# Attention scores multiplied in 32-row groups, two heads side by side, from stacks stored head by head

### What does this kernel compute?

```python
x = L0_attn_x                                   # (4, 1024, 128)
x = x + 0.5 * ffn(_layernorm(x), ...)           # 8 experts of 64, the best 2 gated, and 2 shared
x = x + attn(_layernorm(x), w_qkv, w_o, log_scale)
x = x + 0.5 * ffn(_layernorm(x), ...)
...
# attn: 16 heads of 8
qkv = (x @ w_qkv).reshape(b, n, 3, N_HEADS, D_HEAD)
theta = pos[None, None, :, None] * INV_FREQ[None, None, None, :] * scale[None, :, None, None]
q = _rotate(q, cos, sin); k = _rotate(k, cos, sin)
scores = jnp.einsum('bhqd,bhkd->bhqk', q, k) / math.sqrt(D_HEAD)
scores = jnp.where(causal[None, None], scores, -jnp.inf)
attn = jax.nn.softmax(scores, axis=-1)
out = jnp.einsum('bhqk,bhkd->bhqd', attn, v)
return out.transpose(0, 2, 1, 3).reshape(b, n, d) @ w_o
```

### What was edited?

The four DRAM tensors and the one of maxima become two, `qs_d` and `ks_d`, each stored per batch and set of four heads as 128 rows: 32 for each head, made of 8 rows high, 8 high or low, 8 low or high, and 8 rows of the maximum (queries) or of ones (keys). High parts are stored twice. A round loads two stacks of 128 rows. The padded copies and `qz` are gone: the scores of a head are a matmul over its own 32 rows, `qst[rows]` by `kst[rows]`. A score tile holds two heads, 512 columns of each, of a chunk of `CHUNKS_OF`; the chunk's two tiles hold the four heads. The value sums, the masks and the release of the slots go by chunks (`values(c)` behind the scores of tile 2c+7). The branch for large scores (`need_max`) is adapted likewise.

```diff
 RING = 3
 AHEAD = 6
-
-
-
-VALUES_AFTER = {7: [(0, 0)], 9: [(0, 1)], 11: [(1, 0), (7, 1)], 13: [(1, 1)], 15: [(2, 0), (6, 1)], 17: [(2, 1)],
-                19: [(5, 1), (3, 0)], 21: [(3, 1)], 23: [(4, 1)]}
 BEFORE = ATT_TILES - RING
 TOP = 9
 
 
+
+
+CHUNKS_OF = [
+    [(0, 0, 512, 0)],
+    [(0, 512, 512, 0)],
+    [(1, 128, 384, 0), (3, 384, 128, 384)],
+    [(2, 256, 256, 0), (6, 768, 256, 256)],
+    [(1, 512, 512, 0)],
+    [(2, 512, 512, 0)],
+    [(3, 512, 512, 0)],
+    [(4, 512, 512, 0)],
+    [(5, 640, 384, 0), (7, 896, 128, 384)],
+]
+
+DIAGONAL = {c: [at for kb, q, n, at in parts if q == 128 * kb] for c, parts in enumerate(CHUNKS_OF)
+            if any(q == 128 * kb for kb, q, n, at in parts)}
+MASKED = 2 * len(DIAGONAL)
+
+HALF_DONE = 3
+SUMMED_AFTER = {2 * c + 7: c for c in range(len(CHUNKS_OF))}
+
+
 def counted(count):
 
...
 
-def group_tiles(e):
-
-    if len(GROUPS[e]) == 2 or e == 0:
-        out = []
...
-def pieces(parts):
+def widened(parts):
 
 
 
     wide, out = [], []
-    for g, kb, at in parts:
-        q = P * kb
-        while q < SEQ:
-            n = min(SEQ - q, TILE - at % TILE)
-            more = max(0, 256 - n)
-            if more and at % TILE >= more and q >= more:
-                wide.append((g, kb, q - more, n + more, at - more))
-            else:
-                out.append((g, kb, q, n, at))
-            q, at = q + n, at + n
+    for kb, q, n, at in parts:
+        more = max(0, 256 - n)
+        if more:
+            wide.append((kb, q - more, n + more, at - more))
+        else:
+            out.append((kb, q, n, at))
     return wide + out
 
...
-        qh_d = nc.dram_tensor("qh_d", [BATCH, P, SEQ], F32)
-        ql_d = nc.dram_tensor("ql_d", [BATCH, P, SEQ], F32)
-        kh_d = nc.dram_tensor("kh_d", [BATCH, P, SEQ], F32)
-        kl_d = nc.dram_tensor("kl_d", [BATCH, P, SEQ], F32)
-        m_d = nc.dram_tensor("m_d", [BATCH, P, SEQ], F32)
+
+        qs_d = nc.dram_tensor("qs_d", [BATCH, SETS, P, SEQ], F32)
+        ks_d = nc.dram_tensor("ks_d", [BATCH, SETS, P, SEQ], F32)
         v_d = nc.dram_tensor("v_d", [ROUNDS, P, KB * 4 * 32], F32)
         o_d = nc.dram_tensor("o_d", [BATCH, P, SEQ], F32)
...
-        qz = sb("qz", [P, 2, 4, SEQ], F32R)
...
+
+        def stacked(stack, b, j):
+
+            return stack[b].rearrange("s (g r) q -> (s g) r q", r=32)[:, DH * j:DH * j + DH, :]
 
         def tok(t):
...
-                sp.dma_start(m_d[b].rearrange("p (a q) -> p a q", q=P),
-                             mrow[:, :].unsqueeze(1).to_broadcast([P, KB, P])).then_inc(zero_rows_out, 16)
+                for stack, row in ((qs_d, mrow), (ks_d, ones)):
+                    sp.dma_start(stacked(stack, b, 3).rearrange("h d (a q) -> h d a q", q=P),
+                                 row[:, :].unsqueeze(1).to_broadcast([P, KB, P])).then_inc(zero_rows_out, 16)
 
             def gates_out(S, t, p, reused):
...
-                hi_d, lo_d = (qh_d, ql_d) if kind == 0 else (kh_d, kl_d)
+                stack, his, lo = (qs_d, (0, 1), 2) if kind == 0 else (ks_d, (0, 2), 1)
                 sp.wait_ge(rot_hi, t * 2 + kind + 1)
-                sp.dma_start(hi_d[b, :, at:at + TILE], rh[:, kind, :].bitcast(F32)).then_inc(rot_out[kind], 16)
+                for j in his:
+                    sp.dma_start(stacked(stack, b, j)[:, :, at:at + TILE],
+                                 rh[:, kind, :].bitcast(F32)).then_inc(rot_out[kind], 16)
                 sp.wait_ge(rot_lo, t * 2 + kind + 1)
-                sp.dma_start(lo_d[b, :, at:at + TILE], rl[:, kind, :].bitcast(F32)).then_inc(rot_out[kind], 16)
+                sp.dma_start(stacked(stack, b, lo)[:, :, at:at + TILE],
+                             rl[:, kind, :].bitcast(F32)).then_inc(rot_out[kind], 16)
 
             def values_out(t, p, b):
                 sp.wait_ge(v_staged, t + 1)
...
-                rows = slice(32 * s, 32 * s + 32)
-                for j, (q_d, k_d) in enumerate(((qh_d, kh_d), (qh_d, kl_d), (ql_d, kh_d))):
-                    sp.dma_start(qst[32 * j:32 * j + 32, p, :].bitcast(F32), q_d[b, rows, :]).then_inc(done, 16)
-                    sp.dma_start(kst[32 * j:32 * j + 32, p, :].bitcast(F32), k_d[b, rows, :]).then_inc(done, 16)
-
-            def maxima_in(b, s, p, done):
-                sp.dma_start(qst[96:128, p, :].bitcast(F32), m_d[b, 32 * s:32 * s + 32, :]).then_inc(done, 16)
+                sp.dma_start(qst[:, p, :].bitcast(F32), qs_d[b, s]).then_inc(done, 16)
+                sp.dma_start(kst[:, p, :].bitcast(F32), ks_d[b, s]).then_inc(done, 16)
...
                 for kind in range(2):
-                    sp.wait_ge(rot_out[kind], 32 * (TILES - 2))
+                    sp.wait_ge(rot_out[kind], 48 * (TILES - 2))
                 sp.wait_ge(v_out, 16 * SETS * (TILES - 2))
-                sp.wait_ge(zero_rows_out, 16 * BATCH)
+                sp.wait_ge(zero_rows_out, 32 * BATCH)
                 for p in range(2):
                     stack_in(0, p, p, att_in[p])
-                    maxima_in(0, p, p, att_in[p])
                 for p in range(2):
                     values_in(0, p, p)
...
                 stack_in(b, s, s % 2, att_in[s % 2])
-                maxima_in(b, s, s % 2, att_in[s % 2])
                 count = sp.compute_val(round_done(n))
                 sp.wait_ge(consts_ready, 1)
...
+                pool.memset(ones[:, :], 1.0)
...
+                    pool.wait_ge(rot_out[kind], t * 48)
                 pool.tensor_tensor(out=rl[:, kind, :], in0=rot[:, kind, :], in1=rh[:, kind, :].bitcast(F32),
...
 
-            def mask(w, e, parts):
-                slot = w[1] % PROBS
-                count = pool.compute_val(w[0] + (RING + 1))
+            def mask(base, c, u):
+
+                k, starts = 2 * c + u, DIAGONAL[c]
+                count = pool.compute_val(base + (k + RING + 1))
                 pool.wait_ge(consts_ready, 1)
                 pool.wait_ge(exp_done, count)
-                first, at = parts[0][2], parts[-1][2]
-                if len(parts) == 2:
-                    blocks = pr[:, slot, :].rearrange("p (a b) -> p a b", b=P)[:, 0:KB:at // P, :]
-                    blocks = blocks[:, 0:2, :]
-                    pool.affine_select(out=blocks, in_=blocks, compare_op=ALU.is_ge, fill=0.0, base=0,
-                                       pattern=[[0, 2], [1, P]], channel_multiplier=-1).then_inc(masked, 1)
+                heads_of = pr[:, k % PROBS, :].rearrange("p (h x) -> p h x", h=2)
+                quarters = pr[:, k % PROBS, :].rearrange("p (a x) -> p a x", x=P)
+                if len(starts) == 1:
+                    parts = [heads_of[:, :, starts[0]:starts[0] + P]]
+                elif 2 * starts[1] == TILE:
+                    parts = [quarters[:, 0:8:2, :]]
                 else:
-                    blocks = pr[:, slot, 0:P]
-                    pool.affine_select(out=blocks, in_=blocks, compare_op=ALU.is_ge, fill=0.0, base=0,
-                                       pattern=[[1, P]], channel_multiplier=-1).then_inc(masked, 1)
-
-            def masks(base, groups):
-                for e in groups:
-                    for k, parts in group_tiles(e):
-                        mask((base + k, k), e, parts)
+                    parts = [quarters[:, 4 * h:4 * h + 4:starts[1] // P, :] for h in range(2)]
+                for blocks in parts:
+                    ins = pool.affine_select(out=blocks, in_=blocks, compare_op=ALU.is_ge, fill=0.0, base=0,
+                                             pattern=[[0, blocks.shape[1]], [1, P]], channel_multiplier=-1)
+                ins.then_inc(masked, 1)
+
+            def masks(base, chunks):
+                for c in chunks:
+                    for u in range(2):
+                        mask(base, c, u)
 
             with pool.Fori(0, ROUNDS // 2 - 1) as i:
                 for u in range(2):
-                    masks(i * (2 * ATT_TILES) + u * ATT_TILES, range(len(GROUPS)))
-            masks((ROUNDS - 2) * ATT_TILES, range(len(GROUPS)))
-            masks((ROUNDS - 1) * ATT_TILES, (0, 1))
+                    masks(i * (2 * ATT_TILES) + u * ATT_TILES, DIAGONAL)
+            masks((ROUNDS - 2) * ATT_TILES, DIAGONAL)
+            masks((ROUNDS - 1) * ATT_TILES, (0, 2))
             heads(0)
-            masks((ROUNDS - 1) * ATT_TILES, (2, 3))
+            masks((ROUNDS - 1) * ATT_TILES, (3,))
             front_dev(C, 0)
-            masks((ROUNDS - 1) * ATT_TILES, (4,))
+            masks((ROUNDS - 1) * ATT_TILES, (7, 8))
             heads(1)
 
             tile_steps(pool, step_c)
...
-
-            def pad_q(p, done):
-
-                for g in range(4):
-                    ins = dve.tensor_scalar(qz[:, p, g, :], qst[:, p, :].bitcast(F32), pad_of[:, g:g + 1], None, ALU.mult)
-                ins.then_inc(done, 1)
-
-            def pad_round(n, p, i):
-                dve.wait_ge(att_in[p], (i + 1) * 112)
-                if counted((n - 1) * ATT_TILES):
```

(157 more changed lines are left out.)

### Where does the old version spend its time?

How to read it: one execution, slowest core, us unless ns; L and a number is a source line. 1 busy time by engine, 2 the same in 40 slices (tenths; PEclk the granted TensorE clock), 3 DMA queues, 4 the chain that set the end, 5 groups by cost and what they waited for, 6 DMA issues and landing times. The chain is left out here.

```text
span 686.7 us, 13513 instructions
## 1 busy us (share of the span) xinstructions
PE 597.1 (87%) x3890; PEld 390.9 (57%) x3890; DVE 490.1 (71%) x998; ACT 413.9 (60%) x602; POOL 311.1 (45%) x466
## 2 busy tenths in 40 slices
PE   3688879778865999999999999999999787888887
PEld 2476668657744545444444454444445466766676
DVE  7889998888867066555566665555666699988884
ACT  3274443444142988888888888888888532333331
POOL 5345675477362343434344434343444444444452
PEclk9789999999996999999999999999999999999999
DMA  8522353444369123333232234332322234343333
GB/s 226 154 63 64 124 184 93 154 145 130 112 198 324 31 68 96 99 100 94 66 99 70 71 95 99 99 95 66 99 76 48 63 93 114 95 110 100 79 78 93
DMA packets 44979, 73.26 MB, mean 107 GB/s; under 512 B 8464, under 2 KB 19088, under 8 KB 44944
## 3 DMA queue, kind: packets, MB, share of 16 engines
q1 hardware_dynamic: 43216, 69.70, 36.8%
q10 hardware_dynamic: 1728, 3.15, 1.5%
HBM read 47.40 MB, written 25.43 MB: 106 GB/s over the span
## 5 line engine op out<-in xcount | busy, mean ns | idle before, releaser
L875 ACT ACTIVATE pr<-ps 128x1024 f32<-128x1024 f32 x288 | 275.6, 1027 | 40.9 <-PE ps L1500 32.7
L1482 PE MATMUL ps<-qz,kst 128*128 128x512 f32 (+2 forms) x768 | 181.9, 370 | 2.4 <-issue 2.4
L1482 PEld LDWEIGHTS ps<-qz,kst 128*128 128x128 f32 x768 | 120.9, 191 | 104.2 <-ACT pr L875 86.7
L699 POOL TENSOR_SCALAR_AFFINE_SELECT pr<-pr 128x256 f32<-128x256 f32 x224 | 103.3, 461 | 142.4 <-ACT pr L875 142.4
L1500 PE MATMUL ps<-pr,vv 128*32 128x512 f32 (+3 forms) x1536 | 153.2, 495 | 0.0
L773 ACT ACTIVATE tu<-ps 128x512 f32<-128x512 f32 x80 | 47.5, 593 | 99.5 <-PE ps L1312 97.8
L1229 DVE RECIPROCAL half<-half 128x1024 f32<-128x1024 f32 x15 | 98.3, 6552 | 0.5
L593 POOL TENSOR_TENSOR pr<-pr 128x512 f32<-128x512 f32 x64 | 81.8, 1287 | 37.0 <-DMA pr<-g_d 16.8
L1359 PE MATMUL ps<-w,pr 128*128 128x128 f32 x640 | 85.8, 283 | 9.3 <-POOL pr L593 9.2
L1359 PEld LDWEIGHTS ps<-w,pr 128*128 128x128 f32 x640 | 82.8, 199 | 16.0 <-POOL pr L593 8.5
L1222 DVE COPY half<-ps 128x512 f32<-128x512 f32 x16 | 11.0, 690 | 79.2 <-PE ps L1500 79.2
(11 more groups left out here) (135 smaller groups left out, 768.6 us busy)
## 6 DMA issues: line engine op xcount, KB each, us to landing
pr<-g_d SPq DMA_DIRECT2D x32, 512.0 KB, 6.5
v_d<-vst SPq DMA_DIRECT2D x32, 256.0 KB, 2.4
vv<-v_d SPq DMA_DIRECT2D x16, 512.0 KB, 3.4
qst<-qh_d SPq DMA_DIRECT2D x32, 128.0 KB, 2.6
kst<-kh_d SPq DMA_DIRECT2D x32, 128.0 KB, 3.1
m_d<-mrow SPq DMA_DIRECT2D x4, 512.0 KB, 6.4
qh_d<-rh SPq DMA_DIRECT2D x8, 256.0 KB, 2.0
ql_d<-rl SPq DMA_DIRECT2D x8, 256.0 KB, 2.3
```

Of the source, the lines that this page charges most:

```text
L699: pool.affine_select(out=blocks, in_=blocks, compare_op=ALU.is_ge, fill=0.0, base=0, pattern=[[0, 2], [1, P]], channel_multiplier=-1).then ...
L875: act.activation(pr[:, k % PROBS, :], psS[k % RING], ACT.Exp, scale=SCALE).then_inc(exp_done, 1)
L1482: ins = pe.matmul(psS[k % RING][:, c:c + n], kst[:, p, kb * P:(kb + 1) * P], qz[:, p, g, q:q + n], start=True, stop=True)
```

### What were the times without the change?

| | before |
|---|---|
| time, median of 3 | 687.15 us |
| span of the profiled execution | 686.7 us |
| busy TensorE (share) | 597.1 us (87%) |
| busy VectorE | 490.1 us (71%) |
| busy ScalarE | 413.9 us (60%) |
| busy GpSimd | 311.1 us (45%) |
| moved by DMA | 73.26 MB |

### Faster or slower?

The kernel now needs 5.8% less time.

| | before | after |
|---|---|---|
| time, median | 686.9 us (4 runs, 686.11 to 687.42) | 647.73 us (4 runs, 646.78 to 651.02) |
| span of the profiled execution | 686.7 us | 645.0 us |
| busy TensorE | 597.1 us | 544.8 us |
| busy ScalarE | 413.9 us | 402.7 us |
| busy VectorE | 490.1 us | 437.9 us |

The ratio is 0.9422, with a 95% interval of 0.9385 to 0.946: the kernel is 5.8% faster.

What follows compares the result with a forecast made beforehand. TensorE was taken to set attention's pace by a little, with ScalarE the floor right below. From 687 us, 27 won in attention and 4 ahead of it gave 656 us, between 645 and 674.

Steps and rivals of the forecast that it cites:

- two heads in two 32-row groups of the array stream at once: Attention scores: a pair of heads sits in two row groups; chance 0.88 for faster, 0.08 for slower.
- 0.7 us for a one-part chunk: Attention scores on TensorE: a one-part chunk falls from 1.20 us to about 0.7, with half the streaming.
- the cost of the two-part chunks: Three of nine attention chunks: eight matmuls, about 1.0 us plus fill, 2.2 with values; ScalarE waits 8 us in all.
- 27 us won of 40.9: Attention: of ScalarE's 40.9 us idle before the exponential, 27 counted as won.
- ScalarE's floor: Exponentials in attention: 0.957 us a tile, 1.91 us for two tiles, binding once TensorE needs 1.76.
- 4 us won ahead of attention: Before attention: four stack loads instead of fourteen shorten a 6.61 us wait; doubled high part and larger fill give part back.

### Why was the prediction right, and in which steps it missed?

The forecast was 656 us, in a range of 645 to 674, and faster; 647.7 us were measured (646.8 to 651.0).

**The main cause.** The prediction said that TensorE sets attention's pace by a little, that ScalarE is the floor below it, and that two heads in two 32-row groups of the array stream at once. That is what happened. The scores of two tiles took 0.91 us of TensorE instead of 1.20, ScalarE's idle time before the exponentials fell from 40.9 to 3.2 us, and from first to last exponential attention took 264.9 us instead of 312.4. With the scores multiplied over all 128 rows again, and everything else of the change kept, attention took 312.3 us and the kernel 698.4: the order, the chunks and the masks are worth nothing by themselves. Nor is a matmul of fewer rows cheaper by itself. The last ten score matmuls of attention, at the upper clock level each time, took 1.92 us over 128 rows, 1.90 us when all used rows 0 to 63, and 0.80 us side by side in different row groups; the first eight, at the lower level, took 3.75 us over 128 rows and 3.75 us when all used rows 0 to 31. Side by side is what counts. It need not be within a tile: with both heads of a tile in one row group and the next tile in another, the kernel still took 655.6 us.

**Not reached: 0.7 us for a one-part chunk.** That was the forecast for the four matmuls of 512 columns in a chunk's two tiles. They took 0.91 us, with a wait of the second pair for ScalarE inside. It didn't matter, since ScalarE bound by then: its busy time was 240.00 of 240 us in 240 to 480 us. What the four need without that wait at the upper level, no run shows; ten with narrower ones among them took 0.80.

**Missed: the cost of the two-part chunks.** Such a chunk has eight matmuls, each with its own weight load, and the prediction added these loads up, 0.124 us each, to 1.0 us "plus the fill", 2.2 us with the value sums, which would have left 8 us of waiting. Eight such matmuls took 0.96 us, fill and all. The loads of two row groups go together: the score loads kept TensorE's loading busy for 64.2 us after and 120.9 before, with nearly the same length of one (186 and 191 ns). In all ScalarE waited 3.2 us. Besides, 27 us won of 40.9 leaves 13.9 of waiting, and only these 8 had a reason; the other 5.9 had none.

**Missed: ScalarE's floor.** The prediction divided the busy time by the tiles, 275.6 / 288 = 0.957 us, and took that for the least (1.91 us for two tiles). Part of it was the cost of waiting. Exponentials that follow each other in the kernel before (timeline of ScalarE), all four of one run and the first three of another:

```profile
297.03 3.77 ACT L875 ACTIVATE pr<-ps 128x1024 f32<-128x1024 f32 x4 [0.52 <-PE ps L1500]
301.28 2.86 ACT L875 ACTIVATE pr<-ps 128x1024 f32<-128x1024 f32 x3 [0.48 <-PE ps L1500]
```

Four take 0.91 us more than three: a further tile costs 0.91 to 0.92, and each run of them 0.11 on top, the end of its last one, which the next tile hides when it follows at once. The kernel before waited 79 times, so some 79 x 0.11 = 8.7 us of its busy time was that, an estimate that covers most of the 11.3 us by which the busy time fell; after, 264.3 / 288 = 0.918. With 128 rows in the new order ScalarE waited 139 times, and 264.3 + 139 x 0.11 = 279.6 us is near its busy time of 279.0. So the ceiling of the gain was 40.9 + 11.3 us and not 40.9. "ScalarE: Activation LUTs" of the Trainium skill, section "What ACT_TABLE_LOAD costs", states that activations back to back overlap by about 93 ns; the trace's 0.11 us is close to it.

Together these made attention win 47.5 us where 27 were forecast.

**Missed: 4 us won ahead of attention.** 6.9 us were lost there. The prediction saw both that fewer stack loads sit in SyncE's queue and that the fill of constant rows grows, and put the balance on the wrong side. The store of the first gates is behind the fills in SyncE's queue; it was issued at 19.65 us before, and after (SyncE's timeline) at 24.77:

```profile
9.12 3.59 SPq L331 DMA_DIRECT2D qs_d<-mrow  x1
...
23.41 1.25 SPq L331 DMA_DIRECT2D ks_d<-ones  x1
24.77 2.00 SPq L341 DMA_DIRECT2D g_d<-gT  x1
```

The first gated product started at 37.1 us instead of 30.3, and the shift lasted until attention. With the four fills of ones moved behind the first gates it started at 31.0, attention started 6.2 us earlier, and the kernel took 643.8 us. The gain from the stack loads was real in the queue and void in the transfer. The rows after:

```profile
206.44 0.35 SPq L370 DMA_DIRECT2D qst<-qs_d  x1
...
210.76 0.65 SPq L357 DMA_DIRECT2D qs_d<-rl  x1
...
220.89 0.62 ACT L780 CAST rh<-rot 128x512 fp32r<-128x512 f32 x1 [6.94 <-DMA qs_d<-rl]
```

The store of the low queries was issued 4.3 us behind the first stack load, where it had been 7.8 (198.43 and 206.27 us), but the cast that waits for it came 10.1 us after its issue, where it had been 6.9. The DMA engines were full in both kernels while the cast waited, before and after:

```profile
206.27:213.12 6.85, 6.28 (x20) 4.55 (x20) 6.60 (x8) 0.24 (x2) 0.74 (x1) 0.62 1.03 352
```

```profile
210.76:220.89 10.13, 7.13 (x24) 5.43 (x24) 5.88 (x7) 3.19 (x11) 1.84 (x2) 0.66 1.02 355
```

From the first stack load to the cast it was 14.7 us before and 14.5 after: the transfers, with the DMA engines at shares of 1.03 and 1.02, are the likely limit, and not the number of issues (no run changed that alone). So ScalarE's wait stayed, 6.94 against 6.61 us.

**Where the sum ended up.** 687 - 27 - 4 = 656 was forecast; 686.7 - 47.5 + 6.9 - 1.1 = 645.0 is the profiled span. The first term was 20.5 us too small and the second had the wrong sign, 10.9 us off the other way. That the forecast came within 8 us of the measured 647.7 is in part luck: neither of its two terms was right in size.

### What carries over to other kernels?

The busy time of an engine divided by its instructions is not its floor if it waits often (here 0.957 against 0.918 us): take the step between runs of n and n + 1 instructions that follow each other, and count the end of each run as time that a faster partner gives back. Matmuls with few rows gained here only with neighbours in different row groups, across tiles as well as within one. A bulk fill that nobody needs soon should be issued behind the first small transfer that somebody waits for; here moving 2 MB brought 4 us more (647.7 to 643.8).

### What did the runs show of the hardware?

**Four row groups stream at once.** When attention begins after the change, no wait stands between its first two tiles, and their four matmuls, in four row groups, start 3 to 4 ns apart:

```profile
225.62 0.80 PE L1453 MATMUL ps<-qst,kst 32*128 32x512 f32 x4 [2.39 <-issue]
```

The granted clock was 0.50 there (224 to 232 us). At the same clock four such matmuls took 2.07 us when all scores came from rows 0 to 31.

**TensorE's busy time alone doesn't tell the granted clock.** With every score from rows 0 to 31, attention began at the lower level, as it does after the change too (0.50 in 224 to 232 us of both), but the clock didn't rise in attention: TensorE was busy in 540.00 of 540 us at a clock of 0.50. With every score from rows 0 to 63 it was back at 1.00 only for the last ten. After the change it was at 1.00 from 240 us on. With one row group for each tile it came later (0.50 in 232 to 240 us, 0.75 in 240 to 248, 1.00 in 248 to 256). With 128 rows, where nothing runs side by side, it came earliest:

```profile
232.00:240.00 8.00, 7.75 (x46) 4.00 (x48) 0.73 (x1) 7.97 (x10) 3.68 (x8) 0.98 0.31 104
240.00:480.00 240.00, 240.00 (x1772) 116.06 (x1773) 144.02 (x96) 213.76 (x221) 84.85 (x168) 1.00 0.29 91
```

These are the windows of the kernel with all 128 rows in the new order. Why the clock stayed low in two kernels, no run here shows. What it cost was large: 948.3 and 944.8 us against 698.4, with no overlap of the scores in any of the three.
